# A mixture of layers on one core: 32-bit value products in the mLSTM loop, paired row products, and an exchanged order of two banks in the attention loop

## The chip, the cores and the metric

One core of a Trainium2 chip runs the whole kernel. The metric is the device time of one execution in microseconds (us). Three runs of the kernel before gave 598.91, 602.55 and 603.16 us, so the median is 602.55 us. One more execution was profiled; its time was 601.63 us and its span, from the first to the last instruction, 599.9 us.

## The reference, cut to what matters

The input x has 16 batches of 128 rows of 128 numbers. Two layers follow one another, each an attention and a feed-forward part, each with a residual: a cross attention of 16 heads with a geometric bias that is computed from boxes, a quantised feed-forward part, an mLSTM attention of 8 heads, and a mixture of experts. The change touches the first and the third. Of the third, per batch and head:

```python
cs = cumsum(log_sigmoid(fg)) ; log_D = tril(cs - cs.T) + ig.T       # 128 x 128
max_log_D = max(log_D, axis=-1)
D = exp(log_D - max_log_D)
C = (q @ (k.T / sqrt(16))) * D                                      # the weighted matrix
normalizer = maximum(abs(C.sum(-1)), exp(-max_log_D))
h = C / (normalizer + 1e-6) @ v                                     # 128 x 16
h = h * rsqrt(mean(h * h) + 1e-6)
```

## The kernel before, in words

The kernel is one program in five parts, each a block in which the five engines have an instruction list of their own, written out by hand; semaphores set the order between the engines, and all of them meet at the end of a block. The parts are: a preparation, the attention loop, the quantised feed-forward part, the mLSTM (a preparation block and a loop block), and the experts.

**The attention loop** (attention_loop, from line 721) runs over 16 batches b. Two consecutive batches are called an even and an odd slot (`par` 0 and 1), since the geometric bias is made for two batches at once: for the next two batches the even slot does the distances (L1174 on VectorE), the squares (L1046 on ScalarE), the clips (L1180) and the logarithms (L1050), the odd slot the whole turns and fractions (L1186, L1193), the sines (L1062) and the 16-bit high part (L1068, `high_emb`), with the low part on GpSimd (L822, `low_emb`). ScalarE loads another function table for logarithm, sine and exponential. Beside that each slot does, for its own batch, scores (L895, L899), maxima (L885), exponentials (L1076), bias products (L904, L907), their product with the exponentials (L1137, `weigh`), the value products (L916), and, for the next batch, the projections q and k (L863) in two halves. The projections pass through two PSUM banks, aux[0] and aux[1]. At the end of a slot TensorE projects the second half of q into aux[0] and of k into aux[1]; ScalarE copies q out (L1024, `q_out`) and VectorE copies k out (L1154, `k_out`). The output product of the batch before (L929, `out_proj`) goes into aux[0] and therefore waits for q_out:

```python
996                pv(par, 1)
998                    q_proj(b + 1, 1, 0)
1000                   k_proj(b + 1, 1, 1)
1003                       pe.wait_ge(q_ready, 2 * (b + 1) + 2)
1005                   out_proj(0)
```

**The mLSTM preparation** (mlstm_phase, lines 1665 to 1821) normalises x, transposes it, forms the 16 gate numbers per row (L1795), turns them (L1818), and computes per batch and head a running sum, a gain and a peak (L1766 to L1781). The exponent log_D - max_log_D is made on TensorE as a product of six rows: the gain and the peak, each in three bf16 parts. For that, each part is brought by DMA from 128 partitions into single partitions: 12 DMAs of rowX on SP's queue (L1688) and 12 of rowW on GpSimd's (L1717), each for 32 partitions (4 batches of every fourth). GpSimd also makes the low part of the values (L1702) and brings the low part of q (L1339, 8 DMAs), and VectorE makes the low parts of the experts' weights (L1785), which only the last part of the kernel needs.

**The mLSTM loop** (lines 1823 to 1986), per batch: TensorE writes the mask (L1880, two products of 512 columns), adds the exponents (L1888, eight products of six rows, all of a batch at the same 32 partitions), and makes the scores (L1899, eight products of 48 rows, alternately from partition 0 and 64). ScalarE takes the exponential (L1931, `decays`), VectorE multiplies it with the scores into `cmat` (L1961, `weigh`). ScalarE then makes a 16-bit high part of cmat (L1936, `high`) and GpSimd the low part (L1862). One batch later TensorE makes the value products (L1909, `values`): per head three products of 16-bit parts, with a 128x128 part of cmat as the loaded (stationary) operand and 17 columns of values passing through, 24 per batch. ScalarE copies the sums out (L1940), VectorE squares and sums them (L1968, L1973).

Of the kernel before, what the change touches and what calls it, by code (L numbers as in the profile page):

```python
# [18 lines left out]
P = 128  # L19
# [82 lines left out]
def build(nc, T, out, stage):  # L102
    ctx = ExitStack()
    with ctx:
# [54 lines left out]
        with ExitStack() as for_mlstm:  # L159
            ahead = dict(  # L160
                kS=sb("kS", [P, GH1, B, P], F16, for_mlstm),
                rowW=sb("rowW", [P, B // 4, H1, P], BF16, for_mlstm),
                rowX=sb("rowX", [P, B // 4, H1, P], BF16, for_mlstm),
# [53 lines left out]
def prepare_phase(nc, T, sb, scope, x_sb, ctx_sb, ctxT2, ident, identb, bnst, mv, rstd, steps,  # L217
# [109 lines left out]
    with nc.Block() as block:  # L327
# [90 lines left out]
        def _(pool):  # L418
# [16 lines left out]

            order.add(g.memset(vx2[:, :, 0, :, DK:], 1.0))
# [284 lines left out]
def attention_loop(nc, T, sb, scope, x_sb, ctxT2, identb, ident, bnst, mv, later, steps,  # L721
# [70 lines left out]
    with nc.Block() as block:  # L792
# [18 lines left out]
        def _(pool):  # L811
# [37 lines left out]
        def _(pe):  # L849
# [96 lines left out]
            def slots(b, par, half):  # L946
# [72 lines left out]
        def _(act):  # L1019
# [59 lines left out]
            def slots(b, par, half):  # L1079
# [44 lines left out]
        def _(dve):  # L1124
# [77 lines left out]
            def slots(b, par, half):  # L1202
# [11 lines left out]
                if par == 0 and made(b + 2):  # L1214
                    distance(b + 2, 0)
# [16 lines left out]
                if not last:  # L1232
                    neg_max(b + 1, 1)
# [372 lines left out]
def mlstm_phase(nc, T, sb, scope, x_sb, ctx_sb, ctxT2, ident, identb, bnst, mv, rstd, steps, later, ahead):  # L1606
# [10 lines left out]
    PARTS = ((0, 0), (0, 1), (1, 0))  # L1617

# [7 lines left out]
    gates = sb("gates", [P, 2, B, H1], F32, scope)  # L1626
# [11 lines left out]
    eguard = sb("eguard", [P, B, H1], F32, scope)  # L1638
# [3 lines left out]
    v2 = sb("v2", [P, 2, B, H1, VW], F16, scope)  # L1642
    decay = sb("decay", [P, G, GH, P], F32, scope)
    cmat = sb("cmat", [P, 2, G, GH, P], F32, scope)
    cmat2 = sb("cmat2", [P, 2, 2, G, GH, P], F16, scope)
# [7 lines left out]
    peak_in = [sem(f"ml_peak_in{k}") for k in range(4)]  # L1653
    gain_in = [sem(f"ml_gain_in{k}") for k in range(4)]

    def place(b):

        return 4 * (b % 4) + b // 4

    def row_of(a, k, row):  # L1660

        at = 32 * k + row
        return a[at:at + 1].rearrange("o b h q -> o (b h) q")

    with ExitStack() as prep, nc.Block() as block:
        psT = [prep.enter_context(nc.psum_tensor(f"psMT{i}", [P, 4, P], F32)) for i in range(2)]
        psI = prep.enter_context(nc.psum_tensor("psMI", [P, B, 2, H1], F32))
# [6 lines left out]
        abs_ready, soft_ready, gain_ready, guard_ready, guard_psum, eg_ready, vhi_ready = (  # L1674
            sem(n) for n in ("ml_abs_ready", "ml_soft_ready", "ml_gain_ready", "ml_guard_ready",
                             "ml_guard_psum", "ml_eg_ready", "ml_vhi_ready"))

        @block.sync
        def _(sp):
# [6 lines left out]
            for k in range(4):  # L1686
                for part in range(NSPLIT):
                    sp.dma_start(row_of(rowX, k, part), peak3[32 * k:32 * k + 32, part]).then_inc(peak_in[k], 16)  # L1688

        @block.gpsimd  # L1690
        def _(pool):
# [3 lines left out]
            order.add(g.memset(v2[:, 0, :, :, HW1:], 1.0))  # L1695
            order.add(g.memset(v2[:, 1, :, :, HW1:], 0.0))
# [18 lines left out]
            for k in range(4):  # L1715
                for part in range(NSPLIT):
                    pool.dma_start(row_of(rowW, k, NSPLIT + part),  # L1717
                                   gain3[32 * k:32 * k + 32, part]).then_inc(gain_in[k], 16)

        @block.scalar  # L1720
        def _(act):
# [7 lines left out]
            nc.scalar.copy(v2[:, 0, :, :, 0:HW1],  # L1729
                           ctx_sb[:].rearrange("p b (h e) -> p b h e", h=H1)).then_inc(vhi_ready, 1)  # L1730
# [7 lines left out]
            nc.scalar.activation(eguard[:].rearrange("p b h -> p (b h)"), psE[:], ACT.Exp,  # L1738
# [3 lines left out]
        def _(dve):  # L1742
# [6 lines left out]
                                   op1=ALU.subtract).then_inc(gk_ready, 1)  # L1749
            layernorm_all(v, steps, 3, order, dve, B - 4, bnst, mv, rstd)  # L1750
# [10 lines left out]
            for k in range(2):  # L1761
                v.scalar_tensor_tensor(out=gates[:, k], in0=psI[:, :, k], scalar=1.0 / W_UP,
                                       in1=gb[:, k].unsqueeze(1).to_broadcast([P, B, H1]), op0=ALU.mult,
                                       op1=ALU.add).then_inc(gates_ready, 1)
# [18 lines left out]
            for n, (raw, hi, lo) in enumerate(expert_halves(later)):  # L1783
                dve.wait_ge(later["moe_hi"], n + 1)
                v.scalar_tensor_tensor(out=lo, in0=raw, scalar=W_UP, in1=hi, op0=ALU.mult,  # L1785
                                       op1=ALU.subtract).then_inc(later["moe_lo"], 1)

        @block.tensor
        def _(pe):
            mm_ = nc.tensor.matmul  # L1790

            def gate_products(b, s, src):

                for x_part, w_part in PARTS:
                    mm = mm_(psI[:, place(b)].rearrange("p k h -> p (k h)"), src[:, x_part, b], gk2[:, w_part, s],  # L1795
# [20 lines left out]
            pe.wait_ge(gates_ready, 2)  # L1816
# [560 lines left out]
```

## Time and profile before

| | |
|---|---|
| runs | 598.91, 602.55, 603.16 us |
| profiled execution | 601.63 us, span 599.9 us |
| busy TensorE (products) | 463.9 us, 77% of the span |
| busy VectorE, ScalarE, GpSimd | 422.4 (70%), 377.7 (63%), 244.4 us (41%) |
| mean granted TensorE clock | 0.844 |
| value products, mLSTM loop | first at 434.3 us, last at 487.84 us |

In the rows, PE is TensorE's products and PEld its weight loads, which overlap with them; DVE is VectorE, ACT ScalarE, POOL GpSimd, SP the queue that issues most DMAs. A name followed by L and a number is a line of the kernel before. An arrow in square brackets names the idle time before an instruction and what ended it. A busy TensorE counts an instruction from its start to its modelled end, so that busy times of consecutive products overlap; the distance between starts says more.

### The profile page before, as it was taken

How to read it: one execution, taken by the hardware profiler on the slowest of the kernel's cores; microseconds unless marked ns; L12 is line 12 of the kernel's file. 1: busy time of each engine (PE TensorE's matmuls, PEld its weight loads, DVE VectorE, ACT ScalarE, POOL GpSimd, SP SyncE). 2: the span in 40 equal slices, each digit the busy share in tenths (PEclk: the TensorE clock that was granted, in tenths of full speed). 3: DMA queues.
4: the chain of work that ended last, by engine and by line, in shares of the span. 5: the costliest groups of instructions: out<-in, count | busy, mean ns of one | idle time of the engine just before them, and what ended most of it. 6: DMA issues, size and time to landing. Idle time of an engine off the chain costs nothing. (4 is left out here: it accounts for less than half of the span.)

```text
span 599.9 us, 15136 instructions
## 1 busy us (share of the span) xinstructions
PE 463.9 (77%) x5721; PEld 351.8 (59%) x5721; DVE 422.4 (70%) x998; ACT 377.7 (63%) x700; POOL 244.4 (41%) x228
## 2 busy tenths in 40 slices
PE   6266699999999999899999765541398832899996
PEld 5255577787777778787778651431255521366664
DVE  7975967868878786976777668985144468766664
ACT  4674658887787878778874548533266743665453
POOL 2630614233333323323232304418578733075663
PEclk9768979999999999999999965655555555899999
DMA  8206000000000000000000033005000000000001
GB/s 214 73 1 140 17 2 3 3 2 0 0 0 0 1 1 3 0 0 0 0 1 1 3 54 54 0 3 108 12 2 1 3 0 0 1 2 19 19 2 35
DMA packets 19407, 11.67 MB, mean 19 GB/s; under 512 B 10040, under 2 KB 17296, under 8 KB 19360
## 3 DMA queue, kind: packets, MB, share of 16 engines
q1 hardware_dynamic: 18528, 10.34, 7.6%
q0 software_dynamic: 768, 0.70, 0.6%
q8 instruction: 30, 0.49, 0.3%
q14 instruction: 17, 0.14, 0.1%
q10 hardware_dynamic: 64, 0.00, 0.0%
HBM read 6.64 MB, written 1.05 MB: 13 GB/s over the span
## 5 line engine op out<-in xcount | busy, mean ns | idle before, releaser
L828 POOL TENSOR_TENSOR gprob<-gprob 128x512 f16<-128x512 f32 x64 | 75.0, 1173 | 149.7 <-ACT gprob L1042 149.4
L1130 DVE TENSOR_REDUCE negmax<-psM 128x4 bf16<-128x512 f32 x64 | 43.6, 683 | 18.7 <-PE psM L885 18.7
L1042 ACT CAST gprob<-gprob 128x512 f16<-128x512 f32 x64 | 39.7, 621 | 26.6 <-DVE gprob L1137 26.6
L907 PEld LDWEIGHTS psG<-kron,emb 128*128 128x128 f16 x768 | 48.9, 99 | 9.5 <-issue 0.3
L1137 DVE SCALAR_TENSOR_TENSOR gprob<-psG,prob 128x512 f32<-128x512 f32 x64 | 44.0, 687 | 14.5 <-PE psG L907 7.3
L907 PE MATMUL psG<-kron,emb 128*128 128x128 f16 x768 | 54.0, 220 | 0.0
L1961 DVE SCALAR_TENSOR_TENSOR cmat<-psMS,decay 128x512 f32<-128x512 f32 x32 | 20.6, 686 | 41.4 <-ACT decay L1931 29.2
L2115 POOL TENSOR_TENSOR inter<-inter 128x512 f16<-128x512 f32 x32 | 37.1, 1159 | 25.8 <-ACT inter L2166 25.8
L1862 POOL TENSOR_TENSOR cmat<-cmat 128x512 f16<-128x512 f32 x32 | 36.3, 1157 | 19.7 <-ACT cmat L1936 19.7
L1076 ACT ACTIVATE prob<-psS 128x512 f32<-128x512 f32 x64 | 34.6, 592 | 15.4 <-PE psS L899 15.3
L929 PE MATMUL aux<-woT,attT 128*128 128x128 f32 x256 | 34.2, 289 | 12.3 <-ACT qT L1024 11.5
L895 PE MATMUL psS<-qT,kT 64*128 64x128 f32 x512 | 38.1, 289 | 4.5 <-DVE kT L1154 2.8
L929 PEld LDWEIGHTS aux<-woT,attT 128*128 128x128 f32 x256 | 31.1, 199 | 14.9 <-ACT qT L1024 14.0
L1024 ACT ACTIVATE qT<-aux,biasT 128x128 f32<-128x128 f32 x128 | 36.6, 371 | 4.3 <-PE aux L863 4.3
L822 POOL TENSOR_TENSOR emb<-wave,emb 128x512 f16<-128x512 f32 x15 | 17.4, 1158 | 52.9 <-ACT emb L1068 52.9
L2159 ACT ACTIVATE act_g<-psEG 128x512 f32<-128x512 f32 x32 | 19.1, 597 | 31.3 <-PE psEU L2276 30.9
L2244 DVE TENSOR_TENSOR prod<-act_g,psEU 128x512 f32<-128x512 f32 x32 | 22.0, 687 | 23.7 <-ACT act_g L2159 23.6
L895 PEld LDWEIGHTS psS<-qT,kT 64*128 64x128 f32 x512 | 31.9, 191 | 8.2 <-issue 3.1
L916 PE MATMUL psV<-vx,gprob 128*128 128x65 f16 x768 | 34.2, 194 | 1.2 <-DVE att L1147 1.2
L863 PE MATMUL aux<-xT,wT 128*128 (+1 forms) x384 | 28.3, 222 | 5.5 <-PEq L327 2.7
L1931 ACT ACTIVATE decay<-psMA 128x512 f32<-128x512 f32 x32 | 17.4, 594 | 23.2 <-PE psMA L1888 23.1
L1154 DVE TENSOR_TENSOR kT<-aux,biasT 128x512 f32<-128x512 f32 x32 | 21.9, 685 | 12.5 <-PE aux L863 12.5
(361 smaller groups left out, 1234.0 us busy)
## 6 DMA issues: line engine op xcount, KB each, us to landing
kS<-ctxT SPq DMA_DIRECT2D x24, 64.0 KB, 2.3
qS<-qT SPq DMA_DIRECT2D x16, 64.0 KB, 2.3
out_dram<-x_sb SPq DMA_DIRECT2D x4, 256.0 KB, 2.3
raw<-in_L_xattn_Wq_dram SPq DMA_DIRECT2D x1, 512.0 KB, 9.9
raw<-in_L_xattn_Wk_dram SPq DMA_DIRECT2D x1, 512.0 KB, 6.5
raw<-in_L_xattn_Wv_dram SPq DMA_DIRECT2D x1, 512.0 KB, 6.7
raw<-in_L_xattn_Wo_dram SPq DMA_DIRECT2D x1, 512.0 KB, 6.2
w<-in_L_ffn_w_dram SPq DMA_DIRECT2D x2, 256.0 KB, 2.9
```

Of the source, the lines that this page charges most:

```text
L828: nc.gpsimd.tensor_tensor(gprob2[:, u % 2, 1], gprob[:, u % 2], gprob2[:, u % 2, 0], ALU.subtract).then_inc(gplo_ready, 1)
L895: mm_(psS[odd][:, j], kT[rows_of(h), par, h // 2], qT[rows_of(h), par, h // 2], start=(j == 0), stop=False, skip_group_check=True)
L907: mm = mm_(psG[:, :, GN * g:GN * g + GN], emb2[:, par, e_part, g], unit(kron2[:, w_part], u), start=False, stop=(g == NG - 1 and e_part == ...
L916: mm = mm_(v[:, j * (DK + 1):(j + 1) * (DK + 1)], gprob2[:, u % 2, p_part, j], vx2[:, par, v_part, h], start=(j == 0 and p_part + v_part = ...
L929: mm = mm_(aux[into][:, 0], attT[:, c], woT[:, c], start=(c == 0), stop=(c == CH - 1))
L1024: ins = nc.scalar.activation(qT[:, par, c], aux[frm][:, j], ACT.Identity, bias=biasT[:, c:c + 1])
L1042: nc.scalar.copy(gprob2[:, u % 2, 0], gprob[:, u % 2]).then_inc(gphi_ready, 1)
L1076: nc.scalar.activation(prob[:, u % 2], psS[u % 2][:], ACT.Exp, scale=DK ** -0.5 / W_UP ** 2).then_inc(prob_ready, 1)
L1130: v.tensor_reduce(negmax[:, u % 2], psM[u % 2][:], AX.X, ALU.max, negate=True).then_inc(negmax_ready, 1)
L1137: v.scalar_tensor_tensor(out=flat(gprob[:, u % 2]), in0=flat(psG[:]), scalar=1e-6 * G_UP, in1=flat(prob[:, u % 2]), op0=ALU.max, op1=ALU.m ...
L1862: nc.gpsimd.tensor_tensor(cmat2[:, b % 2, 1, g], cmat[:, b % 2, g], cmat2[:, b % 2, 0, g], ALU.subtract).then_inc(clo_ready, 1)
L2115: nc.gpsimd.tensor_tensor(inter2[:, ring, 1], inter[:, ring], inter2[:, ring, 0], ALU.subtract).then_inc(lo_ready, 1)
```

## The change

It has three parts and some moved work.

In the mLSTM loop the 16-bit parts of cmat and of the values are gone. The value products take cmat itself, in 32 bits, and the values in 32 bits (`v1`): 8 products per batch in place of 24. ScalarE's high part and GpSimd's low part of cmat go with the buffers and semaphores for them, and GpSimd's low part of the values too. The four instructions on the experts' weights (L1785) move from VectorE's preparation into its loop, behind batches 3, 6, 9 and 12.

The rows of the exponents are laid out anew: the heads of a batch with even and odd number lie 32 partitions apart, and their products alternate. The 24 DMAs become 6, each from all 128 partitions into four. The gates are written in the new order, by four instructions in place of two, and the bias of the gates is reordered by one more copy. The maximum with `eguard` takes two instructions in place of one.

In the attention loop the second halves change places: k is projected first, into aux[0], q second, into aux[1]; out_proj waits for k_out. VectorE's k_out stands before the maxima of the next batch. In odd slots the first sine and its high part stand before the last `gprob_hi` on ScalarE (and the low part before the last `low_gprob` on GpSimd). The first of the two distances moves from the even slot to the end of the odd slot before it.

```diff
@@ attention_loop
                 for u in range(UN):
+                    if u == 3 and par == 1 and made(b + 1):
+                        low_emb(b + 1, 0)
                     low_gprob(b, u)
...
-                if par == 1 and made(b + 1):
-                    low_emb(b + 1, 0)
...
-                    q_proj(b + 1, 1, 0)
+                    k_proj(b + 1, 1, 0)
                     after(pe, attT_ready, 2 * b)
-                    k_proj(b + 1, 1, 1)
+                    q_proj(b + 1, 1, 1)
                 if not first:
                     if not last:
-                        pe.wait_ge(q_ready, 2 * (b + 1) + 2)
+                        pe.wait_ge(k_ready, 2 * (b + 1) + 2)
                     pe.wait_ge(attT_ready, 2 * b)
                     out_proj(0)
...
+                if par == 1 and made(b + 1):
+                    waves(b + 1, 0)
+                    high_emb(b + 1, 0)
                 gprob_hi(b, 3)
                 if not last:
-                    q_out(b + 1, 1 - par, 1, 0)
+                    q_out(b + 1, 1 - par, 1, 1)
...
                 elif par == 1 and made(b + 1):
-                    waves(b + 1, 0)
-                    high_emb(b + 1, 0)
                     waves(b + 2, 1)
...
                 if par == 0 and made(b + 2):
-                    distance(b + 2, 0)
+                    if known(b, 0):
+                        distance(b + 2, 0)
                     distance(b + 3, 1)
...
                 weigh(b, 3)
                 if not last:
+                    k_out(b + 1, 1 - par, 1, 0)
                     neg_max(b + 1, 1)
                 if par == 0 and made(b + 2):
                     clip(b + 2, 0)
                     clip(b + 3, 1)
-                if not last:
-                    k_out(b + 1, 1 - par, 1, 1)
                 normalise(b, par, 1)
                 if not first:
                     residual(b - 1)
+                if par == 1 and made(b + 3):
+                    distance(b + 3, 0)
@@ mlstm_phase, preparation
+    def rows_of(a, row):
+        return a[row:row + 97:32].rearrange("k j b q -> k (j b) q")
...
-            for k in range(4):
-                for part in range(NSPLIT):
-                    sp.dma_start(row_of(rowX, k, part), peak3[32 * k:32 * k + 32, part]).then_inc(peak_in[k], 16)
+            for part in range(NSPLIT):
+                sp.dma_start(rows_of(rowX, part), peak3[:, part]).then_inc(peak_in, 16)
...
-            pool.wait_ge(vhi_ready, 1)
-            order.add(g.tensor_tensor(v2[:, 1, :, :, 0:HW1], ctx_sb[:].rearrange("p b (h e) -> p b h e", h=H1),
-                                      v2[:, 0, :, :, 0:HW1], ALU.subtract))
...
-            for k in range(4):
-                for part in range(NSPLIT):
-                    pool.dma_start(row_of(rowW, k, NSPLIT + part),
-                                   gain3[32 * k:32 * k + 32, part]).then_inc(gain_in[k], 16)
+            for part in range(NSPLIT):
+                pool.dma_start(rows_of(rowW, NSPLIT + part), gain3[:, part]).then_inc(gain_in, 16)
...
+            order.then(v.tensor_copy(gb_turned[:].rearrange("p k (r j) -> p k r j", r=2),
+                                     gb[:].rearrange("p k (j r) -> p k r j", r=2)))
...
-            for n, (raw, hi, lo) in enumerate(expert_halves(later)):
-                dve.wait_ge(later["moe_hi"], n + 1)
-                v.scalar_tensor_tensor(out=lo, in0=raw, scalar=W_UP, in1=hi, op0=ALU.mult,
-                                       op1=ALU.subtract).then_inc(later["moe_lo"], 1)
@@ mlstm_phase, loop
-                for g in range(G):
-                    n = G * b + g
-                    for j in range(GH):
-                        mm = mm_(psA[n % RING][:, j], rowW[at:at + 2 * NSPLIT, b // 4, 2 * j + g],
-                                 rowX[at:at + 2 * NSPLIT, b // 4, 2 * j + g], start=False, stop=(j == GH - 1),
+                for j in range(GH):
+                    for g in range(G):
+                        at = 32 * (2 * (b % 2) + g)
+                        mm = mm_(psA[(G * b + g) % RING][:, j], rowW[at:at + 2 * NSPLIT, j, b // 2],
+                                 rowX[at:at + 2 * NSPLIT, j, b // 2], start=False, stop=(j == GH - 1),
                                  skip_group_check=True)
...
             def values(b):
-                pe.wait_ge(clo_ready, G * b + G)
+                pe.wait_ge(c_ready, G * b + G)
                 after(pe, n_ready, b - 1)
                 for h in range(H1):
-                    for c_part, v_part in PARTS:
-                        mm = mm_(psN[b % 2][:, h], cmat2[:, b % 2, c_part, h % 2, h // 2], v2[:, v_part, b, h],
-                                 start=(h == 0 and c_part + v_part == 0), stop=(h == H1 - 1 and c_part == 1),
-                                 skip_group_check=True)
+                    mm = mm_(psN[b % 2][:, h], cmat[:, b % 2, h % 2, h // 2], v1[:, b, h], start=(h == 0),
+                             stop=(h == H1 - 1), skip_group_check=True)
...
+            def low_weights(n):
+                raw, hi, lo = expert_halves(later)[n]
+                dve.wait_ge(later["moe_hi"], n + 1)
+                v.scalar_tensor_tensor(out=lo, in0=raw, scalar=W_UP, in1=hi, op0=ALU.mult,
+                                       op1=ALU.subtract).then_inc(later["moe_lo"], 1)
...
+                if b in LOW_AT:
+                    low_weights(LOW_AT.index(b))
```

## Rows read from the trace of the kernel before

**Rows 1.** The page's part 2: granted clock in tenths, 40 slices of 15 us.
```profile
PEclk9768979999999999999999965655555555899999
```

**Rows 2.** Windows: stretch, its length, busy us of each engine, granted clock, DMA share.
```profile
60.00:344.00 284.00, 258.66 (x3754) 216.60 (x3751) 218.42 (x486) 211.59 (x408) 97.31 (x83) 0.99 0.01 2
428.00:489.00 61.00, 50.70 (x672) 30.22 (x672) 26.99 (x63) 39.59 (x81) 42.55 (x39) 0.50 0.01 2
515.00:595.00 80.00, 78.01 (x680) 47.74 (x678) 52.31 (x86) 45.08 (x81) 45.80 (x40) 1.00 0.04 11
```

**Rows 3.** Timeline of one batch of the mLSTM loop: start us, length us, engine, line.
```profile
441.44 1.21 ACT L1936 CAST cmat<-cmat 128x512 f16<-128x512 f32 x2 [0.66 <-DVE cmat L1961]
442.02 1.01 PE L1880 MATMUL psMA<-future,identb 128*128 128x512 bf16 x2
442.25 2.27 POOL L1862 TENSOR_TENSOR cmat<-cmat 128x512 f16<-128x512 f32 x2
442.97 1.03 PE L1888 MATMUL psMA<-rowX,rowW 6*128 6x128 bf16 x8
443.93 0.61 PE L1899 MATMUL psMS<-qS,kS 48*128 48x128 f16 x8
444.58 0.81 PE L1909 MATMUL psMN<-v,cmat 128*128 128x17 f16 x24
445.24 1.01 PE L1880 MATMUL psMA<-future,identb 128*128 128x512 bf16 x2
```

**Rows 4.** Timeline of TensorE: the loop's first and its last products.
```profile
427.97 1.01 PE L1880 MATMUL psMA<-future,identb 128*128 128x512 bf16 x2 [14.94 <-PEq L1665]
487.84 0.81 PE L1909 MATMUL psMN<-v,cmat 128*128 128x17 f16 x24 [3.12 <-POOL cmat L1862]
```

**Rows 5.** Timeline of TensorE: 32-bit products and transposes of the first preparation.
```profile
4.75 1.94 PE L632 MATMUL psA<-place,repeat 128*128 128x64 f32 x8 [4.75 <-DVEq L483]
6.47 2.02 PE L640 MATMUL psB<-ident,kinds 128*128 128x128 f32 x8
8.29 0.64 PE L647 MATMUL psT<-ident,sizes 128*128 128x128 f32 x2
9.28 1.99 PE L640 MATMUL psB<-ident,kinds 128*128 128x128 f32 x13
43.74 2.02 PE L714 MATMUL psA<-woT,biasT 128*128 128x128 f32 x16
```

**Rows 6.** Timeline of the mLSTM preparation: GpSimd, VectorE and the DMA issues.
```profile
406.38 3.91 POOL L1702 TENSOR_TENSOR v<-ctx_sb,v 128x2048 f16<-128x2048 f32 x1 [9.58 <-ACT v L1729]
414.03 4.22 DVE L1785 SCALAR_TENSOR_TENSOR moe_w<-moe_w 128x1152 f16<-128x1152 f32 x3
414.20 1.33 POOL L1709 CAST gain<-gain 128x128 bf16<-128x128 f32 x1
415.57 7.92 SPq L1688 DMA_DIRECT2D rowX<-peak  x12
418.97 0.29 POOL L1713 CAST gain<-gain_left 128x128 bf16<-128x128 f32 x1
419.55 5.93 POOL L1717 DMA_DIRECT2D rowW<-gain  x12 [0.29 <-POOL gain L1713]
```

**Rows 7.** Waits between 80 and 340 us: us in total, times, longest.
```profile
ACT gprob L1042 <- DVE gprob L1137: 23.7, 31, 1.2
PE aux L929 <- ACT qT L1024: 11.5, 14, 0.8
PE psG L904 <- DVE gprob L1137: 3.8, 7, 0.7
```

**Rows 8.** Timeline at the end of an odd slot: ScalarE's table, out_proj, next scores.
```profile
235.63 1.28 ACT L1062 ACT_TABLE_LOAD   x1
235.66 2.05 PE L929 MATMUL aux<-woT,attT 128*128 128x128 f32 x16 [0.83 <-ACT qT L1024]
237.65 1.16 PE L895 MATMUL psS<-qT,kT 64*128 64x128 f32 x16
```

More of the change, by code:

```diff
@@ L161, in build @@
                 kS=sb("kS", [P, GH1, B, P], F16, for_mlstm),
-                rowW=sb("rowW", [P, B // 4, H1, P], BF16, for_mlstm),
-                rowX=sb("rowX", [P, B // 4, H1, P], BF16, for_mlstm),
+                rowW=sb("rowW", [P, GH1, HALF, P], BF16, for_mlstm),
+                rowX=sb("rowX", [P, GH1, HALF, P], BF16, for_mlstm),
                 kS_in=for_mlstm.enter_context(nc.semaphore("ml_kS_in")),
@@ L434, in _ @@
                            .to_broadcast([P, P])).then_inc(bias_in, 16)
+            for spare in (beta, alpha, gamma):
+                order.add(g.memset(spare[:, B], 0.0))
             order.add(g.memset(vx2[:, :, 0, :, DK:], 1.0))
@@ L1652, in mlstm_phase @@
     qS_in, qS_lo_in = sem("ml_qS_in"), sem("ml_qS_lo_in")
-    peak_in = [sem(f"ml_peak_in{k}") for k in range(4)]
-    gain_in = [sem(f"ml_gain_in{k}") for k in range(4)]
+    peak_in, gain_in = sem("ml_peak_in"), sem("ml_gain_in")
     def place(b):
[L1658 to L1663, printed above, removed]
+        return HALF * (b % 2) + b // 2
+    def rows_of(a, row):
+        return a[row:row + 97:32].rearrange("k j b q -> k (j b) q")
     with ExitStack() as prep, nc.Block() as block:
         psT = [prep.enter_context(nc.psum_tensor(f"psMT{i}", [P, 4, P], F32)) for i in range(2)]
-        psI = prep.enter_context(nc.psum_tensor("psMI", [P, B, 2, H1], F32))
+        psI = prep.enter_context(nc.psum_tensor("psMI", [P, B, 2, 2, GH1], F32))
         psF = prep.enter_context(nc.psum_tensor("psMF", [P, 2, P], F32))
@@ L1694, in _ @@
             order.add(g.memset(future[:], MASKED))
-            order.add(g.memset(v2[:, 0, :, :, HW1:], 1.0))
-            order.add(g.memset(v2[:, 1, :, :, HW1:], 0.0))
+            order.add(g.memset(v1[:, :, :, HW1:], 1.0))
             order.sync()
@@ L1761, in _ @@
             for k in range(2):
-                v.scalar_tensor_tensor(out=gates[:, k], in0=psI[:, :, k], scalar=1.0 / W_UP,
-                                       in1=gb[:, k].unsqueeze(1).to_broadcast([P, B, H1]), op0=ALU.mult,
-                                       op1=ALU.add).then_inc(gates_ready, 1)
+                for odd in range(2):
+                    v.scalar_tensor_tensor(out=gates[:, k, odd].rearrange("p r j c -> p c (r j)"),
+                                           in0=psI[:, HALF * odd:HALF * odd + HALF, k].rearrange("p c r j -> p c (r j)"),
+                                           scalar=1.0 / W_UP, in1=gb_turned[:, k].unsqueeze(1).to_broadcast([P, HALF, H1]),
+                                           op0=ALU.mult, op1=ALU.add).then_inc(gates_ready, 1)
             dve.wait_ge(gatesT_psum, 1)
@@ L1794, in gate_products @@
                 for x_part, w_part in PARTS:
-                    mm = mm_(psI[:, place(b)].rearrange("p k h -> p (k h)"), src[:, x_part, b], gk2[:, w_part, s],
+                    mm = mm_(psI[:, place(b)], src[:, x_part, b],
+                             gk2[:, w_part, s].rearrange("p (k j r) -> p k r j", k=2, r=2),
                              start=(b == 0 and s == 1 and x_part + w_part == 0),
@@ L1881, in exponents @@
                         stop=False, skip_group_check=True)
[L1882 to L1889 removed]
+                if b == 0:
+                    pe.wait_ge(peak_in, 16 * NSPLIT)
+                    pe.wait_ge(gain_in, 16 * NSPLIT)
+                for j in range(GH):
[3 more added lines that the diff above has]
+                                 rowX[at:at + 2 * NSPLIT, j, b // 2], start=False, stop=(j == GH - 1),
                                  skip_group_check=True)
[L1891 removed]
+                        if j == GH - 1:
+                            mm.then_inc(a_psum, 1)
             def scores(b):
@@ L1931, in decays @@
                     nc.scalar.activation(decay[:, g], psA[n % RING][:], ACT.Exp).then_inc(d_ready, 1)
-            def high(b, g):
-                act.wait_ge(c_ready, G * b + g + 1)
-                after(act, n_psum, b - 1)
-                nc.scalar.copy(cmat2[:, b % 2, 0, g], cmat[:, b % 2, g]).then_inc(chi_ready, 1)
             def sums(b):
@@ L1943, in _ @@
                 decays(b)
-                for g in range(G):
-                    high(b, g)
                 if b >= 1:
@@ L1959, in weigh @@
                 dve.wait_ge(s_psum, n + 1)
-                after(dve, clo_ready, n - 2 * G + 1)
+                after(dve, n_psum, b - 1)
                 v.scalar_tensor_tensor(out=flat(cmat[:, b % 2, g]), in0=flat(psS[n % RING][:]), scalar=HW1 ** -0.5,
@@ L1992, in _ @@
                                               op0=ALU.mult, op1=ALU.max))
-            order.then(v.tensor_tensor(factor[:].rearrange("p (j k) h -> p j k h", k=4),
-                                       factor[:].rearrange("p (j k) h -> p j k h", k=4),
-                                       eguard[:].rearrange("p (k j) h -> p j k h", k=4), ALU.max))
+            for odd in range(2):
+                fs = factor[:, odd::2].rearrange("p c (j r) -> p c j r", r=2)
+                order.add(v.tensor_tensor(fs, fs, eguard[:, odd].rearrange("p r j c -> p c j r"), ALU.max))
+            order.sync()
             order.then(v.tensor_scalar(factor[:], factor[:], 1e-6, None, ALU.add))
```

35 lines of the change are left out of this document (13 added, 22 removed).

## The prediction

> **What bounds the kernel now.** I read the page's clock line first, then busy time by windows, then the timeline of single batches, then the totals of waits. The clock line shows TensorE at full level through the attention loop and the experts, and at half (5 of 10) between them [rows 1]. The windows say the same by stage: 0.99 granted in the attention loop, 1.00 in the experts, 0.50 throughout the mLSTM loop, that is 1.2 GHz of 2.4 [rows 2]. In all three TensorE is the busiest engine: 258.7 of 284 us, 50.7 of 61 and 78.0 of 80. So TensorE is what to cost, and in the mLSTM loop at the half level.
>
> A batch of the mLSTM loop, by the starts of its groups [rows 3]: mask 442.02 to 442.97, 0.95 us; exponents 0.96; scores 0.65; value products 444.58 to 445.24, 0.66. That is 3.22 us of TensorE. The loop runs from 427.97 to 487.84 + 0.81 = 488.65, 60.7 us, or 3.79 a batch [rows 4]; the rest is waiting for ScalarE's high and GpSimd's low part of cmat (1.21 and 2.27 us a batch), as at the last value products, where TensorE stood 3.12 us for them. Taking these two casts out can free at most the 0.5 to 0.6 us a batch that TensorE waits, unless TensorE's own work gets shorter too.
>
> **The value products, the term that decides.** 24 products of 16 bits with 17 columns take 0.66 us, 0.027 each: the columns hardly count, the loaded 128x128 operand does. The new ones are 8 products of 32 bits, and a 32-bit product is issued as two instructions with a load each: line 640 has 16 products in the code, and its rows hold 8 and 13 and more instructions; line 714 has 8 and its row 16. So there are 16 loads a batch. What does one cost? No row has 17 columns in 32 bits. The nearest is L632 with 64 columns: 8 instructions start at 4.75 and the next group at 6.47, 0.215 us each [rows 5]. L640 right behind has 128 columns: 8 from 6.47 to 8.29, 0.228 each. Twice the columns, the same pace: columns don't set it, the load does. (The printed clock of that stretch is 1.00, but L640 itself goes at 1.99/13 = 0.15 from 9.28 on, still with a slow start in it, and L714 at 2.02/16 = 0.126 where the clock is 1.00, so the first groups ran at the lower level; the record of it begins later.) I take 0.215: 16 x 0.215 = 3.44 us a batch against 0.66. Lower end: 0.107 each, half of it, if a load alone without columns behind it costs half; upper end 0.24, if the 17 columns add to the load.
>
> The Trainium skill, page "TensorE: Matmul & The Clock Gate", section "LDWEIGHTS (loading the stationary operand)", gives columns over 1.2 in ns, so 107 ns for 128 columns whatever the type; by it the 16 loads would be 1.71 us and the whole would come out near 588 us (an estimate by that page). The 0.215 of L632 speaks against it.
>
> **Other terms of that loop.** The exponents' eight products alternate between two groups of 32 partitions, as the scores do between two of 64; I price them as the scores, 0.65 instead of 0.96 (ends: 0.5 and 0.96). Mask and scores stay. A batch becomes 0.95 + 0.65 + 0.65 + 3.44 = 5.69 us of TensorE. Nothing else is as long: VectorE has 27.0/16 = 1.7 us a batch, ScalarE 2.5 less the 1.2 of the high part [rows 2]. The experts' weights (4.22 us in three pieces [rows 6], and a small fourth) go one piece each into batches 3, 6, 9 and 12, 1.4 us beside 1.7 in 5.69, so they cost nothing; with a loop of 3 us that cover would be just enough. Behind the first of them waits the next weigh, which has a whole batch of time. First batch without values 2.25, fifteen of 5.69, last values 3.44: 91.0 us. Against 60.7: **+30.3 us**.
>
> **Before the loop.** Two queues lead up to it [rows 6]. GpSimd spends 3.91 us on the values' low part, later 5.35 us on five small instructions (414.20 to 419.55) which share the time with L1785; the last, after L1785 has ended, takes 0.29 where the first took 1.33. Then 12 DMA issues of 0.494 to 425.48; the loop begins 2.49 later [rows 4]. After: no values' part, no L1785, 3 issues in place of 12. Starting 1.7 earlier (the gain must exist first) at half their length, the five end near 415, the issues at 416.5. SP still has its q transfers in front; its rowX issues begin at 415.57 and take 0.66 each, three end at 417.55. With the same 2.49 behind the later queue the loop begins at 420.0: **-8.0 us**. Ends: -4.5 if GpSimd starts and works as before and only issues 9 fewer, -9.0 if SP's end doesn't bind. A DMA of 128 partitions in place of 32 may cost more to issue; that lies inside these ends. The extra copy of the bias and two more gate instructions are 0.2 to 0.3 us each on VectorE's path there, and already in the 1.7; the second maximum after the loop is **+0.3**.
>
> **The attention loop.** Three waits of TensorE could go [rows 7]: for q_out before out_proj, 11.5 us in 14 slots, 0.82 each; for weigh in the even slots, 3.8 us in 7, 0.54 each; nothing else above 1 us. Ends: -15.3 for both, and +3 if a new wait arises in every slot. In even slots I give both away: k_out takes 0.69 and starts when k is projected, while q is still being projected, so it has ended when q has; and with one distance less in front, the square and so the exponentials come about 1 us sooner. That is 1.36 a pair, of which I keep 1.2, since ScalarE's tables then end last. In odd slots the sine's table, sine and cast (1.28 + 0.63 + 0.62) now stand ahead of q_out. ScalarE had idled about 0.76 there (23.7/31), so q_out ends 1.8 later, near 237.4. out_proj starts 0.7 earlier, at 234.95, and ends at 237.0, and the next scores need q: they start near 237.5 in place of 237.65 [rows 8]. What is late next is q_out itself: 0.15 kept. The distance moved to the end of the odd slot lies beside out_proj and the scores. 7 x 1.35 is 9.4; I take **-9.0**.
>
> **The sum**, against the profiled execution: 601.6 + 30.3 - 8.0 + 0.3 - 9.0 = 615.2 us. The median of the runs shown is 0.9 above the profiled one, so 616 us for the median.
>
> **The rivals.**
> 1. The load without many columns costs half (0.107). Then a batch is 3.97 and the loop 63.5 us, 27.5 less: **588 us, faster than before**. For it: the pairs of one product load the same matrix, and 64 columns of two passes could by themselves fill part of 0.215. Against: 64 and 128 columns keep one pace. The sign turns at 0.13 a load: 13.5 us over 256 loads is 0.053 below 0.215, so about 0.16.
> 2. The clock rises in the new loop. At full level L714's 0.126 a load makes 2.0 us, the other three groups halve to 1.1: 3.1 a batch, 50 us, **575 us**. For it: TensorE is then never idle. Against: in the loop before it was busy 50.7 of 61 us and stood at 0.50 in all of it [rows 2], and most of the new batch is loads of the same kind. The same page of the Trainium skill (Part 1, the clock gate) describes a clock that rises under continued work; by that alone it should rise, and the loop before did not show it.
> 3. The row products don't overlap: exponents stay at 0.96, 16 x 0.31 = 5.0 us more, **621 us**; if the attention loop gains nothing as well, 630.
>
> **How the numbers follow.** My forecast, with its own range 603 to 628 from the ends of its terms (attention -15 or 0, preparation -4.5, exponents +5, loads 0.24 for the upper end), has 0.77 including rival 3; rival 1 has 0.09, rival 2 0.08; 0.06 is left for gains that I don't see. The predicted time is that of the forecast. The range has to reach rival 1 to hold eight in ten: 587 to 627. About 1%, 6 us, is what a measurement of this kernel can tell from no change: within 596.5 to 608.6 lie the low end of the forecast and part of the rest, 0.08. Faster: rivals 1 and 2, 0.17. Slower: 0.75.
>
> **What would show it.** The value products as 256 instructions in 32 bits, 0.21 us from start to start, TensorE without gaps between 420 and 511 (shifted by what the attention loop gives), granted clock 0.50 there; exponents and scores of equal length; out_proj 1.2 us earlier in even slots and scores waiting for q_out in odd ones. I am wrong if the value products go at 0.11 or the clock reads 1.00 in that loop; both show at once in the windows.

## The result and the profile after

The changed kernel takes 609.02 us in the median of 4 runs (608.27 to 609.26), the kernel before 600.73 us on the same chip (598.55 to 603.16): a ratio of 1.0135, with a 95% interval of 1.0084 to 1.0185. It is slower by 8.3 us, as forecast, and 7 us below the 616 us predicted. Its profiled execution took 608.27 us with a span of 606.5 us, 6.6 us more than the span of before.

The clock line of the page after, 40 slices of 15.2 us, answers to [rows 1]: between the attention loop and the experts it shows eleven fives in a row, where before there were nine with a six among them.

```profile
PEclk9567999999999999999999755555555555799999
```

The windows by stage (stretch, length, busy us of each engine, granted clock, DMA share, GB/s) answer to [rows 2]. The middle one is the new mLSTM loop: TensorE is busy in 86.99 of 87 us, and its clock is 0.50 all the same. ScalarE fell from 39.59 to 21.44 us and GpSimd from 42.55 to 6.26: the casts are gone. With them went the 10 us in which TensorE had stood idle (61 less 50.70), but TensorE's own work grew from 50.70 to 86.99 us.

```profile
60.00:331.00 271.00, 257.29 (x3761) 215.10 (x3757) 217.05 (x491) 211.51 (x409) 96.84 (x83) 1.00 0.01 2
407.00:494.00 87.00, 86.99 (x543) 67.43 (x543) 30.59 (x66) 21.44 (x47) 6.26 (x6) 0.50 0.00 1
521.00:601.00 80.00, 77.65 (x663) 47.69 (x674) 52.38 (x86) 45.19 (x81) 45.09 (x39) 0.99 0.04 11
```

One batch of that loop after, in order of its starts, answers to [rows 3]; the last lines answer to [rows 4]. The first line is the mask product of the loop's first batch (at 407.01), the last one the value products of the last two batches.

```profile
407.01 1.01 PE L1871 MATMUL psMA<-future,identb 128*128 128x512 bf16 x2 [7.33 <-PEq L1669]
...
430.89 1.01 PE L1871 MATMUL psMA<-future,identb 128*128 128x512 bf16 x2
431.84 0.61 PE L1879 MATMUL psMA<-rowX,rowW 6*128 6x128 bf16 x8
432.38 0.61 PE L1891 MATMUL psMS<-qS,kS 48*128 48x128 f16 x8
432.92 3.60 PE L1900 MATMUL psMN<-v,cmat 128*128 128x17 f32 x16
436.35 1.01 PE L1871 MATMUL psMA<-future,identb 128*128 128x512 bf16 x2
...
487.52 7.01 PE L1900 MATMUL psMN<-v,cmat 128*128 128x17 f32 x32
```

From start to start the value products take 436.35 - 432.92 = 3.43 us for 16 loads, 0.214 each; the exponents 0.54, the scores 0.54, the mask 0.95: 5.46 us a batch. The loop runs from 407.01 to 494.53, 87.5 us in place of 60.7.

The preparation after, answering to [rows 6]:

```profile
398.44 0.47 POOL L1707 CAST gain<-gain 128x128 bf16<-128x128 f32 x1 [2.50 <-DVE gain L1771]
400.36 0.29 POOL L1711 CAST gain<-gain_left 128x128 bf16<-128x128 f32 x1
400.95 2.15 POOL L1714 DMA_DIRECT2D rowW<-gain  x3 [0.30 <-POOL gain L1711]
402.49 1.89 SPq L1691 DMA_DIRECT2D rowX<-peak  x3
```

GpSimd's five small instructions and the short gap to its first issue take 2.5 us in place of 5.35, its three issues end at 403.1, SP's at 404.4, and the loop starts 2.6 us later. SP issues last, but it is not what the loop waits for. The trace's view of the line that ends the block has the time in which each engine empties its queue there (DRAIN: length in ns, start in us):

```profile
L1669 POOLq DRAIN  x1: 4758/4758/4758, 401.8 to 401.8; - x1
L1669 SPq DRAIN  x1: 600/600/600, 404.4 to 404.4; - x1
L1669 SPq EVENT_SEMAPHORE  x1: 17/17/17, 406.7 to 406.7; - x1
```

SP is done at 405.0, GpSimd at 406.6, and right after that all engines pass the end of the block. So GpSimd's queue is still the later one. Its transfers of 128 partitions land a median of 3.7 us after their issue, where those of 32 partitions took 1.7 before.

The attention loop's waits of TensorE after (us in all, times, longest), answering to [rows 7], and the end of an odd slot, answering to [rows 8]:

```profile
PE psS L897 <- ACT qT L1026: 2.6, 7, 0.4
PE psG L906 <- DVE gprob L1140: 1.2, 2, 0.7
```

```profile
226.11 2.05 PE L931 MATMUL aux<-woT,attT 128*128 128x128 f32 x16
228.53 1.16 PE L897 MATMUL psS<-qT,kT 64*128 64x128 f32 x16 [0.37 <-ACT qT L1026]
```

The wait of out_proj for q_out (11.5 us before) is gone. In its place the next scores wait for q_out, 0.37 us, in the odd slots only.

The ledger of the two profiled executions, with what the prediction had:

| stage | predicted | measured | from |
|---|---|---|---|
| attention, to the last out_proj | -9.0 | -12.8 | end at 335.56 for 348.33 |
| from there to the loop's start | -8.0 | -8.2 | 71.45 for 79.64 |
| mLSTM loop | +30.3 | +26.8 | 87.52 for 60.68 |
| loop's end to the experts' first product | +0.3 | +0.2 | 17.36 for 17.19 |
| experts | 0 | +0.6 | 94.61 for 94.01 |
| sum | +13.6 | +6.6 | |

### The profile page after: what moved, and what is told of

Its sections match the earlier page's. It is cut to its first block and busy times, and to the rows that moved or that the text cites. A ratio compares the mean times of both kernels' runs of the same rounds, so it can differ in the third digit from the quotient of the medians.

```text
span 606.5 us, 14780 instructions
## 1 busy us (share of the span) xinstructions
PE 501.2 (83%) x5580; PEld 390.0 (64%) x5593; DVE 419.9 (69%) x1006; ACT 359.3 (59%) x668; POOL 196.9 (32%) x188
## 5 line engine op out<-in xcount | busy, mean ns | idle before, releaser
L1900 PEld LDWEIGHTS psMN<-v,cmat 128*128 128x128 f32 x256 | 55.7, 330 | 2.9 <-issue 2.9
L1900 PE MATMUL psMN<-v,cmat 128*128 128x17 f32 x256 | 57.3, 376 | 0.0
L1078 ACT ACTIVATE prob<-psS 128x512 f32<-128x512 f32 x64 | 34.6, 592 | 13.7 <-PE psS L901 13.5
L1860 POOL TENSOR_TENSOR x_sb<-x_sb,xn 128x512 f32<-128x512 f32 x4 | 5.4, 1354 | 88.7 <-DVE xn L2003 88.7
```

What stands on the lines that cost most here:

```text
L1078: nc.scalar.activation(prob[:, u % 2], psS[u % 2][:], ACT.Exp, scale=DK ** -0.5 / W_UP ** 2).then_inc(prob_ready, 1)
L1900: mm = mm_(psN[b % 2][:, h], cmat[:, b % 2, h % 2, h // 2], v1[:, b, h], start=(h == 0), stop=(h == H1 - 1), skip_group_check=True)
```

## The experiments

**The parts one by one.** Four kernels on one chip, in 4 runs each beside 7 of the kernel before (600.19 us): the change without its value part; the kernel before with the attention part, with the row part, with the value part. The edits in short:

```diff
 e1: - values(b), v1, low_weights in the loop   + cmat2, v2, high, low parts, as before
 e2: + k_proj first, k_out early, sine early, distance late     (before otherwise)
 e3: + rowW/rowX in two groups of rows, 6 transfers, 4 gate instructions
 e4: + cmat, v1 in 32 bits, no casts, low_weights in batches 3, 6, 9, 12
```

> The changed kernel with the value products, their casts and the experts' weights as in the kernel before; the attention loop and the paired row products stay. Theory (the 32-bit loads are the whole loss): TensorE's 16 loads of 0.214 us a batch go, the loop is again set by the casts and lies between 54 us (60.7 less 16 x 0.42 for the paired products) and 60.7; the attention loop keeps its -12.8 us; 577 to 584 us in all. Rival (the loop grew for another reason, the weighing that now waits for the value products themselves): the loop stays above 75 us and the whole above 595.

> The kernel before with the part in the attention loop alone. Theory (each stage keeps its own gain): out_proj 0.9 us earlier in even slots, 0.3 to 0.7 in odd ones, 4 us in the first slots, nothing elsewhere: 12.8 less, 588 us. Rival (half of the attention gain came from the later stages being placed otherwise, such as a clock that rises at another moment): 593 to 597 us.

> The kernel before with the paired row products and their 6 transfers alone. Theory: the exponents take 0.54 us in place of 0.96; the loop, which also waits for the casts, gains between 0 and 6.7 us, and starts 4.5 us earlier because 9 issues of 0.494 us go from GpSimd's queue: 590 to 597 us. Rival (the whole 8 us of the preparation hang on the transfers): start 8 us earlier, 586 to 593 us.

> The kernel before with the 32-bit value products alone (the experts' low weights moved into the loop with them). Theory: a batch is 0.95 + 0.96 + 0.54 + 3.43 = 5.88 us, the loop 94 us, +33.4; without GpSimd's low part of the values and VectorE's 4.2 us the loop starts 1.5 to 3.5 us earlier: 631 to 634 us. Rival (the parts help each other, the loss alone is as small as in the whole change): under 625 us.

| kernel | us | ratio to before, interval | its mLSTM loop |
|---|---|---|---|
| e1, without the value part | 584.18 | 0.9732 (0.9708 to 0.9757) | 57.55 us |
| e2, attention alone | 589.13 | 0.9820 (0.9799 to 0.9841) | 61.01 us |
| e3, rows alone | 594.51 | 0.9907 (0.9867 to 0.9947) | 57.57 us |
| e4, values alone | 627.92 | 1.0470 (1.0434 to 1.0506) | 94.25 us |

So two parts gain, 11.1 and 5.7 us, and the third loses 27.7. The loss is the 32-bit products: with them undone the loop is 57.6 us. The shorter exponents save TensorE 16 x 0.42 = 6.7 us, but e3's loop is only 3.1 us shorter, because there the casts are still waited for (13.6 us in e3's loop). Where TensorE is the bound, the same pairing gives all of it: 94.25 of e4 less 87.52 of the whole change is 6.7. That goes the way in which the parts' sum, +11.0, lies above the whole, +8.3; the difference itself is within the interval of the whole (5.0 to 11.1 us). In the preparation neither part alone gives the 7.2 us between the first gate product and the loop (24.06 for 31.27): rows alone give 3.0, values alone 3.3. With the rows alone GpSimd, which still makes the low part of the values, empties its queue last, 6.2 us after SP; with the values alone SP, with its 12 issues, is last by 1.2 us. Against the expectations, e3 lies inside its 590 to 597 us, e2 is 1 us above its 588, e1 0.2 us above its 577 to 584, and e4 3 us below its 631 to 634.

The batch of e4 shows the exponents on one group of rows, 447.14 to 448.10, as before, and the loads of the change:

```profile
442.22 0.61 PE L1885 MATMUL psMS<-qS,kS 48*128 48x128 f16 x8
442.76 3.59 PE L1894 MATMUL psMN<-v,cmat 128*128 128x17 f32 x16
446.19 1.01 PE L1866 MATMUL psMA<-future,identb 128*128 128x512 bf16 x2
447.14 1.03 PE L1874 MATMUL psMA<-rowX,rowW 6*128 6x128 bf16 x8
448.10 0.50 PE L1885 MATMUL psMS<-qS,kS 48*128 48x128 f16 x6
```

**Is it the load?** e5 loads half the matrix's columns and leaves out the rows of the result that belong to the other half. e6 streams eight times the columns behind each load, the values of all heads, and adds all heads up in one place.

```diff
 e5: - mm_(psN[b % 2][:, h], cmat[:, b % 2, h % 2, h // 2], v1[:, b, h], ...
     + mm_(psN[b % 2][0:64, h], cmat[:, b % 2, h % 2, h // 2, 0:64], v1[:, b, h], ...
 e6: + mm_(psN[b % 2][:], cmat[:, b % 2, h % 2, h // 2], v1[:, b], ...
```

> The changed kernel in which each 32-bit value product loads 64 of its matrix's 128 columns; the other 64 rows of the result are left out (num is filled with ones there). Theory (the load sets the pace, in proportion to its columns): 0.107 us in place of 0.214 each, 1.7 us a batch, the loop 60 us in place of 87.5, 581 us in all. Rival (a fixed price for every 32-bit instruction): the pace stays at 0.214 and the whole at 608.

> The changed kernel with 136 columns streamed in each value product in place of 17 (all heads' values behind every head's matrix, so the result is a wrong sum). Theory (the load sets the pace and hides the columns, as between 64 and 128 columns in the first preparation): 0.23 to 0.25 us a load, 3.7 to 4.0 us a batch, the loop 92 to 97 us, 612 to 617 us in all. Rival (columns set it): eight times 0.214, above 900 us.

e5 took 583.58 us (one run; 581 were expected), its loop 61.8 us (60 expected) at a clock of 0.50. A batch of it:

```profile
443.22 1.89 PE L1901 MATMUL psMN<-v,cmat 128*64 128x17 f32 x16
445.04 1.03 PE L1872 MATMUL psMA<-future,identb 128*128 128x512 bf16 x2
```

16 loads take 1.82 us, 0.114 each against 0.214: half the columns, a little over half the time. The load sets the pace, by its columns.

e6 took 574.75 us (one run), less than either kernel, where both theories had it slower than the changed one. Its first value products, its windows line and a later batch:

```profile
410.42 3.99 PE L1900 MATMUL psMN<-v,cmat 128*128 128x136 f32 x16
414.20 1.04 PE L1871 MATMUL psMA<-future,identb 128*128 128x512 bf16 x2
```

```profile
415.00:460.00 45.00, 45.00 (x488) 36.18 (x488) 28.01 (x62) 19.01 (x42) 0.00 (x0) 1.00 0.01 2
```

```profile
440.30 0.40 PE L1879 MATMUL psMA<-rowX,rowW 6*128 6x128 bf16 x8
440.62 0.40 PE L1891 MATMUL psMS<-qS,kS 48*128 48x128 f16 x8
440.95 2.12 PE L1900 MATMUL psMN<-v,cmat 128*128 128x136 f32 x16
```

The first 16 wide products, with the clock still at 0.50, take 3.78 us, 0.236 each in place of 0.214 with 17 columns: at the same clock level eight times the columns cost a tenth more, as the theory had it. What it had wrong is the clock, which is 1.00 in the rest of the loop. From 440.95 to the next batch's mask at 442.91 the 16 wide products take 1.96 us, 0.123 each, and the whole loop 54.3 us. Rival 2, a loop at full clock, can happen; here it came with other products than the change has.

**The pairing.** e7 issues four row products on one group of 32 rows and then four on the other.

```diff
 e7: - for j in range(GH):          + for g in range(G):
     -     for g in range(G):       +     for j in range(GH):
```

> The changed kernel with the row products issued group after group again, four on one group of 32 rows and then four on the other. Theory (alternating groups overlap, and TensorE is the bound, so nothing hides them): exponents 0.96 in place of 0.54 us, 16 x 0.42 = 6.7 us more, 615 us. Rival (they overlap in any order, or the time hides elsewhere): 608 us.

It took 607.26 us (one run), no more than the change, and its exponents take 0.55 us:

```profile
442.31 0.61 PE L1879 MATMUL psMA<-rowX,rowW 6*128 6x128 bf16 x8
442.86 0.61 PE L1891 MATMUL psMS<-qS,kS 48*128 48x128 f16 x8
```

My theory is wrong in its second half: that a batch has two groups of rows makes the gain; the order in which they are issued does not matter. The single records start in pairs 13 ns apart, two every 0.106 us, though the second of a pair was issued four products behind the first.

**The first slots of the attention loop.** The prediction counted nothing there, and the first out_proj came 3.3 us earlier (90.21 for 93.51). In the first slot of before TensorE waited 2.83 us for k_out behind the clips, and its clock was 0.72 between 72 and 84 us; after it waits 1.32 us and the clock holds at 1.00. e8 puts k_out behind the clips again in that slot alone (lines joined and shortened here).

```diff
 e8: + if not first:
           k_out(b + 1, 1 - par, 1, 0)
       neg_max(b + 1, 1); clip(b + 2, 0); clip(b + 3, 1)
     + if first: k_out(b + 1, 1 - par, 1, 0)
```

> The changed kernel in which, in the first slot of the attention loop alone, k_out stands behind the two clips again. Theory (the first slot gave 4.0 us that the prediction left out: TensorE waits 2.8 us in place of 1.3 there, its clock falls to half for 7 us): first out_proj at 93 to 94 us in place of 90.2, 612 us in all. Rival (only the longer wait counts, the clock would have held or fallen anyway): 1.5 us or less, under 610.5.

It took 609.68 us (606.83 to 612.24), 1.0129 of before (1.0071 to 1.0188), not to be told from the change, which is the rival's side (under 610.5). Its scores there wait the 2.83 us again and the clock is 0.86; its first out_proj comes at 92.68. But other kernels with the change's own order had 0.88 there and 92.48, and e4, with the old order, 0.92 and 91.04. Over all, the ten profiled executions with the new order have it at 88.99 to 92.48 (mean 90.9), the three with the old at 91.04 to 93.51 (mean 92.6). The first slots are worth some 1.7 us on these means, which is less than the spread of either group, so this gain is not shown. Most of the 3.3 is the clock: counted from the loop's first scores, the first out_proj comes after 33.0 us in the five runs of the new order in which the clock did not fall on the way, after 34.3 in e1, where it fell once, after 35.9 in e9, where it fell twice, after 34.1 in e4, where it fell once with the old order, and after 36.9 in the profile of before. What makes it fall there stays open.

**Using the clock.** In the edits, v1_flat stands for v1 with its last three dimensions as one. e9 is to get the clock of e6 with the reference's sums: it lets each head's product write its own 17 columns first and 119 more behind them, which the next heads overwrite. e10 does the same with the 16-bit products and their casts. e11 and e12 leave the value products narrow, in 32 and in 16 bits, and issue the mask product again instead. e10 and e12 keep the experts' weights in the loop, as the change has them.

```diff
 e9:  + mm_(psN[b % 2][:, at:at + WIDE], cmat[:, b % 2, h % 2, h // 2],
      +     v1_flat[:, b * WIDE + at:b * WIDE + at + WIDE], start=True, stop=True)   # at = 17 h, WIDE = 136
 e10: + the same, three products a head, v2 and cmat2 in 16 bits, high and low as before
 e11: + for again in range(5): the mask product    + 18 products without use ahead of the loop
 e12: + for again in range(4): the mask product    + the same 18, value products in 16 bits
```

> The changed kernel with 136 columns streamed in each 32-bit value product, laid so that the result is the reference's: a head's own 17 columns come first, and the 119 behind them fall where the next heads overwrite them. Theory (the wide products of the run before raised TensorE's clock, and nothing else): granted clock 1.00 from the second or third batch on, 0.123 us a load, 3.14 us a batch, the loop 54 us, 573 to 576 us in all. Rival (that run was short for another reason, its wrong sums): clock 0.50, the loop 92 us, 612 us.

> The changed kernel with the value products in 16 bits and their casts as before, 24 of them with 136 columns each. Theory (at full clock TensorE needs 1.07 + 24 x 0.057 = 2.4 us a batch, and GpSimd's 2.27 us with its constants becomes the bound): clock 1.00, 2.7 to 2.9 us a batch, the loop 45 to 50 us, its start 3 us later for the values' low part: 566 to 573 us. Rival (the clock stays at 0.50): 4.75 us a batch, 76 us, 596 to 600 us.

> The changed kernel, narrow 32-bit value products, with each batch's mask product issued five times in place of once (the result is the same) and 18 products without use ahead of the loop. Theory (the clock, not the columns of the value products, made the wide runs short; a load of 32 bits costs half at the full level): clock 1.00, 0.107 to 0.126 us a load, 1.07 + 1.7 to 2.0 + 8 x 0.213 = 4.5 to 4.8 us a batch, the loop 72 to 77 us, 591 to 597 us. Rival (wide columns are what shortens a load): 0.21 a load and 5.5 to 6.2 us a batch at whatever clock, above 608 us.

> The changed kernel with the value products in 16 bits and narrow, each batch's mask product issued four times and 18 products without use ahead of the loop. Theory (any work of TensorE that raises the clock does; what it adds lies in the time in which TensorE waits for GpSimd): 1.07 + 0.33 + 6 x 0.213 = 2.7 us of TensorE a batch at clock 1.00, 2.7 to 3.0 us a batch, 566 to 574 us, level with the wide 16-bit products within 1%. Rival (the clock stays at 0.50): 5.25 us a batch, 84 us, 606 to 610 us.

On one chip, beside 601.42 us of the kernel before (7 runs): e9 576.59 us, 0.9598 (0.9541 to 0.9655); e10 587.21 us, 0.9774 (0.9716 to 0.9832); e11 598.94 us in its one run; e12 591.90 us, 0.9852 (0.9790 to 0.9915).

e9 came out close to what was expected (573 to 576 us, loop 54), and it beats both kernels. Its windows line over the loop, and two groups of a batch, of 3.14 us:

```profile
409.00:463.00 54.00, 53.35 (x544) 41.67 (x544) 30.58 (x66) 21.54 (x48) 6.41 (x7) 0.93 0.01 2
```

```profile
418.05 2.12 PE L1903 MATMUL psMN<-v,cmat 128*128 128x136 f32 x16
420.01 0.59 PE L1873 MATMUL psMA<-future,identb 128*128 128x512 bf16 x2
```

e11 shows that it is the clock and not the columns of the products. Its narrow 32-bit loads at the full level (1.00 between 433 and 442 us; 0.94 over the whole loop):

```profile
436.42 1.96 PE L1904 MATMUL psMN<-v,cmat 128*128 128x17 f32 x16
438.22 2.32 PE L1875 MATMUL psMA<-future,identb 128*128 128x512 bf16 x10
440.48 0.40 PE L1883 MATMUL psMA<-rowX,rowW 6*128 6x128 bf16 x8
```

1.80 us for 16 loads, 0.113 each, against 0.214 at the half level. The fillers themselves cost 1.7 us a batch (2.26 us of mask products in place of 0.53), so little is left of it. The loop is 80.5 us, above the 72 to 77 expected, as the clock fell now and then, and with it the whole is 2 us above the 591 to 597 expected.

For e10 and e12 my expectations (566 to 573 and 566 to 574 us) failed: the clock is 0.87 and 0.88 over their loops, yet these take 65.1 and 69.2 us, more than the 57.6 of e1 at the half level. A batch of e10 (L1984 is a piece of the experts' weights, L1858 a constant of the next stage):

```profile
437.72 3.38 POOL L1867 TENSOR_TENSOR cmat<-cmat 128x512 f16<-128x512 f32 x2 [0.30 <-ACT cmat L1942]
437.90 2.19 DVE L1984 SCALAR_TENSOR_TENSOR moe_w<-moe_w 128x1152 f16<-128x1152 f32 x1
439.45 0.40 PE L1892 MATMUL psMA<-rowX,rowW 6*128 6x128 bf16 x8
439.88 1.09 ACT L1937 ACTIVATE decay<-psMA 128x512 f32<-128x512 f32 x2 [0.48 <-PE psMA L1892]
440.51 1.29 DVE L1967 SCALAR_TENSOR_TENSOR cmat<-psMS,decay 128x512 f32<-128x512 f32 x2 [0.41 <-ACT decay L1937]
441.07 1.16 POOL L1858 TENSOR_SCALAR_AFFINE_SELECT spread<-spread 128x1024 bf16<-128x1024 bf16 x1
441.16 1.61 PE L1915 MATMUL psMN<-v,cmat 128*128 128x136 f16 x24 [0.99 <-POOL cmat L1867]
441.23 1.22 ACT L1942 CAST cmat<-cmat 128x512 f16<-128x512 f32 x2 [0.27 <-DVE cmat L1967]
442.31 2.27 POOL L1867 TENSOR_TENSOR cmat<-cmat 128x512 f16<-128x512 f32 x2
442.61 0.60 PE L1884 MATMUL psMA<-future,identb 128*128 128x512 bf16 x2
444.64 1.55 PE L1915 MATMUL psMN<-v,cmat 128*128 128x136 f16 x23 [0.78 <-POOL cmat L1867]
```

What bounds it is a chain, not an engine: exponents at 439.45, decay, weighing, cast, low part to 444.58, and only then this batch's value products at 444.64, 5.2 us later; the mask of the batch after the next queues behind those on TensorE. Two batches are in the chain at a time, and TensorE's part of it got longer where products were added. From the exponents to their value products takes 5.0 us in most batches of e1, at the half level, and 4.8 at best in e10 and e12; from there to the exponents two batches on takes 1.6 us in e1, 2.0 in most batches of e10 and 2.4 in most of e12. So a round over two batches is 6.6 us in e1 and no shorter in e10 (6.8) and e12 (7.2). Two things lengthen single rounds: batches at the half level, where the second piece took up to 3.7 us in e10, and the experts' weights. Three of the 16 low parts take 3.4 us in place of 2.27 in both kernels, each beside a piece of these weights on VectorE, as at 437.72; in e1, which has them back in the preparation, none does. I had priced the engines' busy times and left the chain out. The 32-bit products take casts and low part out of it; that is what the change could give, once the clock is up.

## Why the prediction was right, point by point

- **The value products.** 0.215 a load from the 64-column rows [rows 5] was right: 0.214. That columns do not set the pace was right as well (0.236 for 136 columns in e6's first batch), and e5 shows the load by itself. Rival 1 (half of it) is out for this loop. Its text has the sign turn at 0.13 a load, but the sum beside it (0.215 less 13.5 us over 256 loads) gives 0.16; that is the figure to use. The Trainium skill, page "TensorE: Matmul & The Clock Gate", section "LDWEIGHTS (loading the stationary operand)", by which 128 columns take 107 ns, agrees with the 0.113 of e11 at the full level and not with the 0.214 of this loop at the half level.
- **The batch, mis-sized.** The one term of the loop that was off is 0.65 each for exponents and scores. The 0.65 of [rows 3] is from the scores' start to the value products' start and holds 0.11 us of waiting for GpSimd's low part; both groups take 0.54. 16 x 0.22 = 3.5 us: that is the difference between +30.3 and +26.8. Rival 3 did not come.
- **The clock.** 0.50 through the loop with TensorE never idle, as forecast. Rival 2's condition, TensorE without gaps, was met and the clock did not rise; by this trace continued work alone, the rule that the prediction cited from the Trainium skill's same page (Part 1, the clock gate), is not enough in this loop. e6 and e9 show the rival's price nearly right: 50 us estimated, 54.3 and 53.4 measured, each with a first stretch at the half level.
- **The preparation, the right number by the wrong queue.** -8.0 predicted, -8.2 measured. The prediction had SP's queue bind and the loop follow 2.49 us behind its last issue. What the trace shows is GpSimd's queue: its last issue ends at 403.1, ahead of SP's, but the loop follows it by 3.9 us in place of 2.49, since its transfers land later. That this comes to nearly the predicted time is luck. Of the 8.2, 7.2 lie behind the first gate product; the other 1.0 is mostly VectorE's first instruction there, 0.96 us in the profile of before and 0.20 after, and e2, which has the preparation of before, also shows 0.20. Both causes were needed, as e3 and e4 show. That the experts' weights cost nothing in the loop holds: its batches are all 5.46 us.
- **The attention loop, mis-sized.** A pair of slots was to give 1.35 us, 1.2 of it in the even slot and 0.15 in the odd; from scores to scores it gives 1.58, 1.37 (18.09 to 16.72) and 0.21 (17.42 to 17.21). There are six such pairs, 9.5 us, and not seven, 9.4: two small errors that cancel, so the sum for the steady part was met. What was left out is the first slots, 3.3 us in these two profiles, most of it the clock's. In 4 runs the attention part alone gives 11.1 us.
- **The sum.** -3.8 (attention), -3.5 (loop), -0.2, -0.1 and +0.6 make up the 7.0 us between +13.6 and +6.6. The +0.6 is the experts': they begin at the half level, and the clock rose 11.4 us after their first product in place of 9.2.

## What to carry to other kernels

Count loads, not columns: three 16-bit products of a split were cheaper than one 32-bit product, 0.66 us against 3.43 a batch, since each of the latter is two loads at eight times the price (0.027 and 0.214 us). Where a stage with TensorE busy all the time shows half the clock, look there first: columns streamed behind loads that hide them cost 0.010 us a load here, and the loop got 34 us shorter. And before pricing a stage by its busiest engine, follow one batch through all its engines: with the casts in the chain, TensorE at the full level brought 0.2 us of 5.0 on the way to the value products, and the added products cost more than that.

## What the runs showed of the hardware that was not expected

- Two kernels with the same loads, the same order and the same busy TensorE differ in the granted clock, 0.50 and 1.00. Before it rose in e6, TensorE had issued one batch of value products with 136 columns each (410.42 to 414.20; the clock is 0.50 up to 415.0 and 1.00 from 415.1). In e9 it rose within the first such batch (413.59 to 416.87; 0.50 up to 416.3 and 1.00 from 416.4).
- A 32-bit load with its 136 columns takes 0.123 us at the full level and 0.236 at the half level; with 17 columns it takes 0.113 (e11) and 0.214.
- Row products on two groups of 32 rows run side by side even if all of one group are issued ahead of the other (e7). The Trainium skill, same page, Part 3 on packing small matmuls, has products start and end strictly in the order of issue; the records of e7 show otherwise, and pairs 13 ns apart.
